# A new order of the first two batches of a cross-attention and quantized feed-forward kernel, with ten products that nobody reads

## The chip, the cores and the metric

The kernel runs on one core of one Trainium2 chip. The metric is the device time of one execution in microseconds (us). The engines are TensorE (PE; its weight loads are shown as PEld), VectorE (DVE), ScalarE (ACT), GpSimd (POOL) and SyncE (SP, which here only issues DMAs); ACT and POOL issue DMAs too.

## What is computed

Eight batches, each with x of 128 channels x 256 positions and a context of the same size. Cross-attention with 16 heads of 8 channels, then a feed-forward layer whose activations and weights are rounded in blocks of 32 that share an exponent.

```python
q = jnp.einsum('oc,bct->bot', Wq, target) + bq[None, :, None]     # target = layernorm(x)
k = jnp.einsum('oc,bcs->bos', Wk, source) + bk[None, :, None]     # source = ctx_2048
v = jnp.einsum('oc,bcs->bos', Wv, source) + bv[None, :, None]
...
dot = jnp.einsum('bhdt,bhds->bhts', q, k) / math.sqrt(HEAD_DIM)
mask = target_mask[:, :, :, None] * source_mask[:, :, None, :]
dot = mask * dot - (1.0 - mask) * NEG
amap = jax.nn.softmax(dot, axis=-1) * mask
out = jnp.einsum('bhts,bhds->bhdt', amap, v)
...
x = x + attention(layernorm(x), ctx_2048, ...)
gate = _mx_linear(x, w_gate); up = _mx_linear(x, w_up)            # x = layernorm(x)
inter = jax.nn.silu(gate) * up
x = x + _mx_linear(inter, w_down)
```

## The kernel before

**Pairs, batches, steps and units.** Eight batches are projected in four pairs (p = 0 to 3, 512 columns each). Attention goes by batches and by steps k: step k does the first pass of batch k (`qk1`, the scores from which the row maximum is taken) and, from step 2 on, the second pass of batch k − 2 (`qk2`, scores with the maximum subtracted, exponentials, products with the values). A step has eight units n. The feed-forward part follows behind the steps.

**The split.** Queries and keys are float32, and score products take bfloat16. So each projection (`masked_projection` on DVE, tile `qk_f`) is split into three bfloat16 parts (`qk_p`): ACT copies the high part (`high_part`), a remainder is subtracted (`remainder`, tile `qk_r`), ACT copies the middle part (`mid_part`), and the low part is subtracted (`low_part`). For pairs 0 and 1 DVE does the subtractions, for pairs 2 and 3 POOL. The parts are gathered by DMAs (`spread`, six for the keys and six for the queries of a pair) into `ks` and `qs`, from which the score products read six rows per head channel. Two more rows of `ks` and `qs` carry the mask ("fill"): DVE and ACT make them in `fill2`, ACT writes them to DRAM (`fill_write`), and POOL (for pair 0) and SP (for the rest) gather them (`fill_rows`). One more carries the negative row maximum as the "shift": TensorE transposes it (`shift_transpose`), ACT copies its high part (`copy_shift(b, 0)`), DVE subtracts (`shift_remainder`), ACT copies the middle part (`copy_shift(b, 1)`), POOL subtracts the lowest part (`shift_lowest`), SP gathers (`shift_rows`). `qk2` of batch b waits for this.

**Values.** The value bias is split by POOL into three rows of bfloat16 (tile `sg` in the profile, `bv_p` and `bv_k` in the code), copied by a DMA from one partition to three, and added by a product of its own at the head of `project_v(p, 0)`; four products with the context follow (`project_v(p, n)`), which ACT scales and copies into `v_s` (`masked_values`).

**What sets the order.** Every engine runs its own list, written out by hand in its block, in order; semaphores tie the lists together. DMAs queue up by the engine that issues them. Before the change, pairs 2 and 3 are projected at the end of step 0 and in the middle of step 1:

```python
PROJ_UNIT = {7: 2, UNITS + 3: 3}
...
if UNITS * k + n in PROJ_UNIT:
    project(PROJ_UNIT[UNITS * k + n])
if UNITS * k + n < V_TILES * PAIRS:
    project_v((UNITS * k + n) // V_TILES, (UNITS * k + n) % V_TILES)
```

The first score product (`qk1(0, 0)`) waits for the gathers of pair 0 and its fill rows; the maximum of a unit (`max_group`, a DVE reduction of 1024 columns) waits for that unit's `qk1`, and `qk1` of a unit waits for the maximum two units earlier, since two PSUM banks alternate.

## Time and profile before

| | us |
|---|---|
| median of 2 timed runs | 233.99 |
| the two runs | 232.78 and 235.21 |
| the profiled execution | 231.4 |
| its span, first to last instruction | 229.5 |

The profile is of one execution. Times in it count from the start of the span. Busy time of an engine is the time in which it works on an instruction. The chain of waits goes back from the last instruction to what released it, and so on to the start. Lines such as L910 are lines of the kernel before.

### The profile page before, as it was taken

The page shows a single profiled execution, that of the slowest core. Times are in us where ns is not written, and L with a number is a line of the kernel's source. Part 1 is how long each engine was busy: PE and PEld are TensorE (multiplying, and loading weights), DVE is VectorE, ACT ScalarE, POOL GpSimd, SP SyncE. Part 2 cuts the span into 40 slices and gives each one's busy share as a digit, 9 for nine tenths or more (in the row PEclk, how much of TensorE's full clock was granted, in tenths as well). Part 3 has the DMA queues.
Part 4 walks back from the last instruction along what each step waited for, and adds up shares of the span by engine and source line. Part 5 has one row for each costly group of instructions (what it writes and reads, how often), then busy time and mean ns, then how long its engine had stood idle before and what let it go on. Part 6 is the DMA issues. An engine that isn't in the chain of part 4 may idle for free.

```text
span 229.5 us, 4093 instructions
## 1 busy us (share of the span) xinstructions
PE 159.8 (70%) x1368; PEld 67.9 (30%) x1368; DVE 193.1 (84%) x346; ACT 128.0 (56%) x250; POOL 148.3 (65%) x183
## 2 busy tenths in 40 slices
PE   1743589862979687885987769774973576687374
PEld 0110234331323232332333222121121134345263
DVE  7486499995999999999899999978548999899840
ACT  3433110663688684695987866964773326525432
POOL 4146017865278769877974549899826577788840
PEclk9999999995899999799999997997699559979979
DMA  5679999952737612101121011201212000000001
GB/s 159 174 177 253 314 219 199 266 169 60 203 82 204 228 29 53 29 26 31 30 54 30 29 27 29 52 8 46 39 51 48 27 0 26 20 3 23 23 26 69
DMA packets 21876, 20.27 MB, mean 88 GB/s; under 512 B 4744, under 2 KB 20512, under 8 KB 21856
## 3 DMA queue, kind: packets, MB, share of 16 engines
q1 hardware_dynamic: 20224, 18.49, 31.4%
q0 software_dynamic: 624, 0.93, 1.5%
q10 hardware_dynamic: 1008, 0.60, 1.4%
q8 instruction: 11, 0.18, 0.3%
q14 instruction: 9, 0.07, 0.1%
HBM read 10.96 MB, written 2.56 MB: 59 GB/s over the span
## 4 chain that ended last, share of the span: by engine, by line
DVE 24%; PE 21%; issue 15%; POOL 12%; DMA 10%; ACT 7%; SPq 5%; ACTq 1%; POOLq 0%
DVE negmax L910 11%; PE o_bank L1256 5%; POOL qk_p L570 4%; ACT probs L774 4%; SPq L295 4%; PE s_bank L1230 3%; DMA den_c<-att_d 3%; PE o_bank L1179 3%; DMA sg<-sg 2%; PE r_bank L1208 2%; DMA att_d<-o_sb 2%; DMA fill_d<-wf 2%; PE r_bank L1304 2%; DVE xn L1024 2%; PE o_bank L1332 2%
## 5 line engine op out<-in xcount | busy, mean ns | idle before, releaser
L910 DVE TENSOR_REDUCE negmax<-r_bank 128x4 f32<-128x1024 f32 x64 | 77.2, 1210 | 5.5 <-PE r_bank L1208 5.3
L774 ACT ACTIVATE probs<-s_bank 128x512 f32<-128x512 f32 x112 | 61.5, 598 | 17.8 <-PE s_bank L1230 17.2
L1230 PE MATMUL s_bank<-qs,ks 64*128 64x256 bf16 x224 | 39.7, 289 | 16.3 <-ACT probs L774 11.8
L1256 PE MATMUL o_bank<-probs,v_s 128*9 128x256 f32 x512 | 43.5, 414 | 6.5 <-ACT probs L774 4.0
L1208 PE MATMUL r_bank<-ks,qs 64*128 64x256 bf16 x256 | 35.7, 299 | 4.8 <-DMA qs<-qk_p 2.6
L1304 PE MATMUL r_bank<-qk_f,x_qt 128*128 128x512 bf16 x64 | 19.3, 446 | 14.0 <-DVE xn L1024 12.7
L1230 PEld LDWEIGHTS s_bank<-qs,ks 64*128 64x128 bf16 x224 | 14.3, 97 | 41.7 <-ACT probs L774 31.5
L501 POOL TENSOR_TENSOR qk_r<-wf,w_am 128x512 f32<-128x512 f32 x12 | 13.3, 1110 | 11.5 <-DVE w_am L957 9.7
L728 ACT ACTIVATE sg<-r_bank 128x512 f32<-128x512 f32 x16 | 9.6, 598 | 16.6 <-PE r_bank L1304 16.6
L1208 PEld LDWEIGHTS r_bank<-ks,qs 64*128 64x128 bf16 x256 | 14.4, 98 | 13.3 <-issue 5.7
L507 POOL TENSOR_TENSOR qk_r<-qk_r 128x512 f32<-128x512 f32 x12 | 15.3, 1277 | 4.0 <-DVE qk_r L1017 4.0
L560 POOL TENSOR_TENSOR cs<-xn,probs 128x512 f32<-128x512 f32 (+1 forms) x8 | 13.4, 1670 | 6.6 <-DVE probs L957 6.6
L509 POOL TENSOR_TENSOR qk_r<-qk_r 128x512 f32<-128x512 f32 x12 | 15.5, 1288 | 0.9
L570 POOL TENSOR_TENSOR qk_p<-probs 128x1024 bf16<-128x1024 fp8e4 (+1 forms) x8 | 15.0, 1870 | 0.6 <-DVE probs L1033 0.6
L1256 PEld LDWEIGHTS o_bank<-probs,v_s 128*9 128x9 f32 x512 | 7.8, 89 | 24.2 <-ACT probs L774 14.0
L512 POOL TENSOR_TENSOR wf<-qk_r,w_am 128x512 bf16<-128x512 f32 x12 | 13.9, 1158 | 0.9
L636 ACT ACTIVATE v_s<-o_bank,sm_col 128x128 f32<-128x128 f32 x16 | 4.6, 367 | 16.2 <-PE o_bank L1179 16.2
L1033 DVE TENSOR_SCALAR probs<-cs 128x1024 fp8e4<-128x1024 f32 x8 | 12.4, 1556 | 1.0 <-POOL cs L560 1.0
L1304 PEld LDWEIGHTS r_bank<-qk_f,x_qt 128*128 128x128 bf16 x64 | 6.1, 106 | 23.6 <-issue 18.5
L735 ACT ACTIVATE qk_p<-s_bank 128x1024 bf16<-128x1024 bf16 x8 | 8.2, 1024 | 6.2 <-PE s_bank L1317 6.0
L1024 DVE TENSOR_TENSOR xn<-sg,r_bank 128x512 f32<-128x512 f32 x16 | 10.5, 679 | 1.2 <-ACT sg L728 1.2
L436 POOL TENSOR_SCALAR var_e<-mv 128x2 f32<-128x2 f32 x4 | 0.8, 192 | 16.6 <-DVE mv L847 16.5
(122 smaller groups left out, 322.6 us busy)
## 6 DMA issues: line engine op xcount, KB each, us to landing
ks<-qk_p SPq DMA_DIRECT2D x23, 128.0 KB, 2.7
qs<-qk_p SPq DMA_DIRECT2D x23, 128.0 KB, 2.7
att_d<-o_sb SPq DMA_DIRECT2D x32, 36.0 KB
xs<-in_x SPq DMA_DIRECT2D x4, 256.0 KB, 4.7
cs<-in_ctx SPq DMA_DIRECT2D x4, 256.0 KB, 4.7
wf<-in_L_ffn_w_gate SPq DMA_DIRECT2D x1, 1024.0 KB, 14.7
wf<-in_L_ffn_w_up SPq DMA_DIRECT2D x1, 1024.0 KB, 18.5
wf<-in_L_ffn_w_down SPq DMA_DIRECT2D x1, 1024.0 KB, 5.3
```

The lines of the kernel that those rows point to most:

```text
L507: gp.tensor_tensor(w_y[:, c % 2, :], w_y[:, c % 2, :], w_m[:, c % 2, :], ALU.add).then_inc(pool_w, 1)
L509: gp.tensor_tensor(w_y[:, c % 2, :], w_y[:, c % 2, :], w_m[:, c % 2, :], ALU.subtract).then_inc(pool_w, 1)
L512: gp.tensor_tensor(blocks(w_q(c)), blocks(w_y[:, c % 2, :]), per_block(w_am[:, c, 2, :]), ALU.mult).then_inc(wq_done, 1)
L560: gp.tensor_tensor(blocks(y_s[:, b % 2, 0:n]), blocks(inter[:, b % 2, 0:n]), per_block(i_am[:, b, 1, 0:n // MXB]), ALU.mult).then_inc(ys_d ...
L570: gp.tensor_tensor(blocks(i_q[:, b % 2, 0:n]), blocks(i_q8[:, b % 2, 0:n]), per_block(i_am[:, b, 2, 0:n // MXB]), ALU.mult).then_inc(iq_do ...
L774: act.activation(probs[:, u % PR, :, :], s_room(b, n, e).rearrange("p (i t) -> p i t", t=T), ACT.Exp, scale=1.0 / SQRT_HD).then_inc(exp_do ...
L910: ve.tensor_reduce(negmax[:, b % 2, th, :, 2 * g:2 * g + 2], r_bank[m % 2][:, :, :].rearrange("p e (i s) -> p e i s", s=S), op=ALU.max, ax ...
L1024: ve.tensor_tensor(inter[:, b % 2, 512 * hf:512 * hf + 512], sg[:, hf, :], r_bank[hf][:, 1, :], ALU.mult).then_inc(inter_done, 1)
L1208: last = pe.matmul(r_bank[m % 2][:, e, S * i2:S * (i2 + 1)], qs[rows, 2 * h4 + i2, cols_of(b, 128, 128 * th)], ks[rows, 2 * h4 + i2, cols_ ...
L1230: last = pe.matmul(s_room(b, n, e)[:, T * i2:T * (i2 + 1)], ks[rows, 2 * h4 + i2, cols_of(b, 128, 128 * sh)], qs[rows, 2 * h4 + i2, cols_o ...
L1256: last = pe.matmul(o_bank[g // 2][32 * j:32 * j + HD + 1, T * (g % 2):T * (g % 2 + 1)], v_s[:, TH * b + sh, H2 * e + 2 * g + i2, :], probs ...
L1304: last = pe.matmul(r_bank[hf][:, i, :], x_qt[:, th, b * C:(b + 1) * C], w[:, th, 512 * hf:512 * hf + 512], start=(th == 0), stop=(th == TH ...
```

## The change

- POOL instead of ACT makes four copies of the fill rows. POOL splits the value bias ahead of its fill gathers instead of behind them.
- POOL instead of DVE does the remainders and low parts of pair 1. For pairs 1 to 3 it goes remainder, low part, for the keys and then the same for the queries; before, it did two remainders and then two low parts for pairs 2 and 3.
- SP loads x of pair 1 ahead of its context, and issues the gathers of pair 1 ahead of the loads of pair 3 instead of behind them.
- TensorE's projection of a pair is parted into `project_k` and `project_q`. The values of pair 0 are projected ahead of the first score product, and those of the other pairs four units earlier than before. Pairs 2 and 3 are projected inside step 0. Ten products with 256 columns, whose result nobody reads (`keep_busy`), stand ahead of the first unit: two ahead of pair 0's query projection, two ahead of pair 1's, six behind it.
- ACT's and DVE's lists follow. On ACT both shift copies of batch 0 stand ahead of pair 3's splits, and in each later step the second shift copy stands one unit later (n = 4 instead of 3).

TensorE ahead of and into the first unit, before (`s_bank` are the projections, `r_bank0<-ks,qs` the score products, `o_bank0` the values, `sg` the bias rows):

```order
L1159 MATMUL s_bank0<-cs,w_t 128x512
L1165 MATMUL s_bank1<-xn,w_t 128x512
L1146 MATMUL r_bank1<-ident,probs 128x128
L1187 MATMUL r_bank1<-ident,mask_rows 128x16
L1159 MATMUL s_bank0<-cs,w_t 128x512
L1165 MATMUL s_bank1<-xn,w_t 128x512
L1208 MATMUL r_bank0<-ks,qs 128x256 x4
L1176 MATMUL o_bank0<-sg 128x512
L1179 MATMUL o_bank0<-w_t,cs 128x128
L1208 MATMUL r_bank1<-ks,qs 128x256 x4
```

And in the changed kernel, where `r_bank0<-cs,w_t` are the products that nobody reads:

```order
L1159 MATMUL s_bank0<-cs,w_t 128x512
L1191 MATMUL r_bank0<-cs,w_t 128x256 x2
L1169 MATMUL s_bank1<-xn,w_t 128x512
L1146 MATMUL r_bank1<-ident,probs 128x128
L1199 MATMUL r_bank1<-ident,mask_rows 128x16
L1159 MATMUL s_bank0<-cs,w_t 128x512
L1180 MATMUL o_bank0<-sg 128x512
L1183 MATMUL o_bank0<-w_t,cs 128x128 x4
L1191 MATMUL r_bank0<-cs,w_t 128x256 x2
L1169 MATMUL s_bank1<-xn,w_t 128x512
L1191 MATMUL r_bank0<-cs,w_t 128x256 x6
L1225 MATMUL r_bank0<-ks,qs 128x256 x4
```

The bias product and four value products moved ahead of the first score product, between the two projections of pair 1.

POOL ahead of step 0, before (`rstd` is the root of the variance of x, `sg` the split of the value bias, `fill_d` the fill rows in DRAM):

```order
L459 MEMSET sg 3x128
L436 TENSOR_SCALAR var_e<-mv 128x2
L438 TENSOR_TENSOR rstd<-var_e,mhalf 128x2
L303 DMA qs<-fill_d 16x8x512 x2
L303 DMA ks<-fill_d 16x8x512 x2
L466 MEMSET v_s 128x256
L436 TENSOR_SCALAR var_e<-mv 128x2
L438 TENSOR_TENSOR rstd<-var_e,mhalf 128x2
L469 CAST sg<-sg 1x128
L471 TENSOR_TENSOR sg<-sg 1x128
L473 CAST sg<-sg 1x128
L475 TENSOR_TENSOR sg<-sg 1x128
```

And in the changed kernel (`wf<-wf` are the copies of the fill rows):

```order
L462 COPY wf<-wf 8x2x256
L463 COPY wf<-wf 8x2x256
L465 COPY wf<-wf 8x256
L466 COPY wf<-wf 8x256
L436 TENSOR_SCALAR var_e<-mv 128x2
L438 TENSOR_TENSOR rstd<-var_e,mhalf 128x2
L470 CAST sg<-sg 1x128
L472 TENSOR_TENSOR sg<-sg 1x128
L474 CAST sg<-sg 1x128
L476 TENSOR_TENSOR sg<-sg 1x128
L479 DMA sg<-sg 3x1x128
L302 DMA qs<-fill_d 16x8x512 x2
```

The bias split moved ahead of the fill gathers, and four copies came in ahead of the first root.

POOL's work on pairs 2 and 3 up to the shift's lowest part (`shift_h`), before:

```order
L442 TENSOR_TENSOR qk_r<-qk_f,qk_p 128x512 x2
L447 TENSOR_TENSOR qk_p<-qk_r,qk_p 128x512 x2
L442 TENSOR_TENSOR qk_r<-qk_f,qk_p 128x512 x2
L447 TENSOR_TENSOR qk_p<-qk_r,qk_p 128x512 x2
L578 TENSOR_TENSOR shift_h<-shift_r,shift_h 16x256
```

And in the changed kernel the part of pair 3:

```order
L442 TENSOR_TENSOR qk_r<-qk_f,qk_p 128x512
L447 TENSOR_TENSOR qk_p<-qk_r,qk_p 128x512
L442 TENSOR_TENSOR qk_r<-qk_f,qk_p 128x512
L447 TENSOR_TENSOR qk_p<-qk_r,qk_p 128x512
L584 TENSOR_TENSOR shift_h<-shift_r,shift_h 16x256
```

Remainders and low parts alternate, and the shift's lowest part still stands behind all of them.

The core of the diff:

```diff
@@ SP
-            load_c(1)
             load_x(1)
             sp.dma_start(w_raw[:, 2, :], wv).then_inc(ld_wv, 16)
+            load_c(1)
             load_mask(1)
...
-            for p in range(2, PAIRS):
-                load_c(p)
-                load_x(p)
-                load_mask(p)
+            load_c(2)
+            load_x(2)
+            load_mask(2)
             spread_pair(1)
+            load_c(3)
+            load_x(3)
+            load_mask(3)
+            sp.wait_ge(fill_wr, 64)
@@ POOL
+            gp.wait_ge(fill_high, 1)
+            gp.tensor_copy(fill2[:, 0, 0:3:2, :], fill2[:, 0, 1:2, :].to_broadcast([B, 2, T])).then_inc(fills, 1)
+            gp.tensor_copy(fill2[:, 1, 3:6:2, :], fill2[:, 1, 1:2, :].to_broadcast([B, 2, T])).then_inc(fills, 1)
+            gp.wait_ge(fill_mid, 1)
+            gp.tensor_copy(fill2[:, 0, 3, :], fill2[:, 0, 4, :]).then_inc(fills, 1)
+            gp.tensor_copy(fill2[:, 1, 2, :], fill2[:, 1, 4, :]).then_inc(fills, 1)
             gp.wait_ge(halves, 1)
             rstd_of(0, 2, 2)
...
+            for i in range(2):
+                remainder(1, i, 3 + i)
+                low_part(1, i, 3 + i)
...
             for p in range(2, PAIRS):
                 for i in range(2):
                     remainder(p, i, 2 * p + i + 1)
-                for i in range(2):
                     low_part(p, i, 2 * p + i + 1)
@@ ACT
-            for i in range(2):
-                high_part(1, i, (kf_done, qf_done)[i])
-                mid_part(1, i)
+            high_part(1, 0, kf_done)
+            mid_part(1, 0)
             masked_values(0)
+            high_part(1, 1, qf_done)
+            mid_part(1, 1)
             masked_values(1)
...
+            for p in range(2, PAIRS):
+                for i in range(2):
+                    high_part(p, i, (kf_done, qf_done)[i])
+                    mid_part(p, i)
+                if p == 2:
+                    masked_values(2)
+                    copy_shift(0, 0)
+                    copy_shift(0, 1)
             masked_values(3)
...
-                    if 0 <= n - SHIFT_UNIT < 2 and 0 <= k - 1 < B:
-                        copy_shift(k - 1, n - SHIFT_UNIT)
+                    if n in (SHIFT_UNIT, SHIFT_UNIT + 2) and 0 <= k - 1 < B:
+                        copy_shift(k - 1, (n - SHIFT_UNIT) // 2)
@@ DVE
+                    if k == 0 and n in (0, 3):
+                        q = 2 + n // 3
+                        ve.wait_ge(ld_x[q], 16)
+                        statistics(2 * q)
+                        statistics(2 * q + 1)
+                        moments(2 * q, 2 * q + 2)
+                    if k == 0 and n in (2, 5):
+                        q = 2 + n // 5
+                        ve.wait_ge(rstd_done, q + 1)
+                        normalised(2 * q)
+                        normalised(2 * q + 1)
+                    if k == 0 and n in (1, 4):
+                        p = 2 + n // 4
                         masked_projection(p, 0, s_bank[0], k_proj, kf_done)
+                    if k == 0 and n in (3, 6):
+                        p = 2 + n // 6
                         masked_projection(p, 1, s_bank[1], q_proj, qf_done)
@@ TensorE
+            def keep_busy(n):
+
+                for _ in range(n):
+                    pe.matmul(r_bank[0][:, 1, 0:256], w_t[:, 0, :], cs[:, 0:256], start=True, stop=True)
+
+            project_k(0)
+            pe.wait_ge(wt_copied, 2)
+            keep_busy(2)
+            project_q(0)
...
-            project(1)
+            project_k(1)
+            for n in range(V_TILES):
+                project_v(0, n)
+            keep_busy(2)
+            project_q(1)
+            keep_busy(6)
...
+                    if k == 0 and n in (1, 4):
+                        project_k(2 + n // 4)
+                    if k == 0 and n in (3, 6):
+                        project_q(2 + n // 6)
+                    if UNITS * k + n < V_TILES * (PAIRS - 1):
+                        project_v((UNITS * k + n) // V_TILES + 1, (UNITS * k + n) % V_TILES)
```

## Rows read from the trace of the kernel before

**Rows 1.** The page: the span, and each engine's busy time.
```profile
span 229.5 us, 4093 instructions
...
PE 159.8 (70%) x1368; PEld 67.9 (30%) x1368; DVE 193.1 (84%) x346; ACT 128.0 (56%) x250; POOL 148.3 (65%) x183
```

**Rows 2.** The chain of waits up to 60 us: start, us, what.
```profile
18.18 0.26 POOL sg L469
...
20.61 5.52 DMA sg<-sg
...
26.27 0.58 PE o_bank L1176
...
41.71 0.42 PE o_bank L1179 x2
...
47.30 0.33 DVE shift_r L919
...
48.67 2.27 POOL qk_r L442 x2
50.94 2.23 POOL qk_p L447 x2
...
53.82 1.79 DMA qs<-shift_h
...
55.65 0.61 PE s_bank L1230 x2
```

**Rows 3.** Timeline to 32 us: start, us, engine, line, operation, idle before and releaser.
```profile
6.11 0.63 ACT L652 ACTIVATE wf<-wf 8x512 bf16<-8x512 bf16 x1
...
7.50 0.73 POOL L438 TENSOR_TENSOR rstd<-var_e,mhalf 128x2 f32<-128x2 f32 x1
...
7.94 0.32 ACTq L611 DMA_DIRECT2D fill_d<-wf  x1
...
10.64 0.63 ACT L622 ACTIVATE qk_p<-qk_f 128x512 bf16<-128x512 f32 x1 [2.78 <-issue]
...
23.83 0.61 PE L1208 MATMUL r_bank<-ks,qs 64*128 64x256 bf16 x4 [2.62 <-DMA qs<-qk_p]
...
24.68 1.22 DVE L910 TENSOR_REDUCE negmax<-r_bank 128x4 f32<-128x1024 f32 x1
...
28.15 2.49 DVE L910 TENSOR_REDUCE negmax<-r_bank 128x4 f32<-128x1024 f32 x2 [2.25 <-PE r_bank L1208]
```

**Rows 4.** Busy time by stretch (granted clock, DMA share and GB/s last).
```profile
24.68:47.62 22.94, 18.84 (x86) 8.88 (x86) 19.93 (x31) 5.99 (x17) 10.53 (x16) 1.00 1.10 247
47.62:56.73 9.11, 4.10 (x29) 2.12 (x29) 6.78 (x9) 4.18 (x10) 6.13 (x6) 0.77 0.24 68
```

**Rows 5.** DMA issues by window (0:4, 4:6.3, 18.6:22.2): size, us to landing.
```profile
sg<-in_L_xattn_bv POOLq DMA_DIRECT2D x1, 0.5 KB, 3.3
...
xs<-in_x SPq DMA_DIRECT2D x1, 256.0 KB, 3.9
...
xs<-in_x SPq DMA_DIRECT2D x2, 256.0 KB, 5.9
```

**Rows 6.** Timeline from 32 us: the key projections of pairs 2 and 3.
```profile
36.94 2.07 PE L1159 MATMUL s_bank<-cs,w_t 128*128 128x512 f32 x2
...
44.10 1.13 PE L1159 MATMUL s_bank<-cs,w_t 128*128 128x512 f32 x2
```

**Rows 7.** Waits between 60 and 175 us: us in total, times, longest.
```profile
ACT shift_h L703 <- DVE shift_r L919: 11.9, 6, 2.7
```

**Rows 8.** Timeline of step 2: a small DVE operation beside POOL and again later.
```profile
65.67 1.27 POOL L509 TENSOR_TENSOR qk_r<-qk_r 128x512 f32<-128x512 f32 x1
...
66.28 0.69 DVE L949 TENSOR_SCALAR w_am<-w_am 128x16 int32<-128x16 int32 x1
...
73.17 0.16 DVE L949 TENSOR_SCALAR w_am<-w_am 128x16 int32<-128x16 int32 x1
```

**Rows 9.** The chain of waits between 100 and 172 us.
```profile
136.46 0.58 ACT probs L774
```

More of the change, by code:

```diff
@@ L664, in _ @@
             mid_part(0, 0)
+            act.wait_ge(mt_done, 1)
+            act.activation(w_t[:, 2, :], r_bank[1][:, 0, 0:C], ACT.Copy).then_inc(wt_copied, 1)
             high_part(0, 1, qf_done)
+            act.activation(sm_col[:, :], r_bank[1][:, 1, 0:B * TH], ACT.Copy).then_inc(smc_done, 1)
             act.wait_ge(lo0_done, 1)
@@ L859, in masked_projection @@
                     ve.wait_ge(ld_tm[p], 16)
+                if p == 3:
+                    ve.wait_ge(r_done, i + 1)
                 ve.scalar_tensor_tensor(qk_f[:, p % 2, i, :], psum[:, :], bias2[:, i:i + 1],
@@ L885, in _ @@
                 statistics(b)
+            moments(2, 4)
+            masked_projection(0, 1, s_bank[1], q_proj, qf_done)
             low_part(0, 0)
-            masked_projection(0, 1, s_bank[1], q_proj, qf_done)
-            moments(2, 4)
             remainder(0, 1)
```

77 lines of the change are left out of this document (17 added, 60 removed).

## The prediction

> **What bounds the kernel now.** I read the page first: the vector engine (DVE) is busy for 193 of 229.5 us, more than any other engine [rows 1]. Then I followed the chain of waits, since a busy share does not say what ends last. It runs through three stretches. Up to 26 us it is a chain of preparations: POOL splits the value bias into three bf16 rows only after it has issued the fill gathers (start 18.18), the copy of those rows is issued at 20.61 and takes 5.52, and TensorE stands in its queue before the bias product until 26.27 [rows 2]. The first score product had run at 23.83; the second stands behind the bias product, so DVE, which had finished its first maximum at 25.9, gets its second only at 28.15, after 2.25 us of nothing [rows 3]. In the second stretch, from the first maximum at 24.68 to the end of the first shift remainder at 47.62, DVE works 19.93 of 22.94 us and idles 3.01, of which that wait is 2.25 [rows 4]. The third stretch is POOL's: the shift remainder ends at 47.62, POOL takes up pair 3's remainders at 48.67 and its low parts at 50.94, only then the shift's lowest part, whose copy starts at 53.82 and lets the first second-pass product start at 55.65 [rows 2]. DVE had nothing to do for the end of that: 6.78 busy of 9.11 us between 47.62 and 56.73 [rows 4]. After 56 us the steps repeat at DVE's pace. So the change, nearly all of which lies ahead of 56 us, is worth what it moves the start at 55.65.
>
> The time of that start is a sum: the first score product (23.83), 0.85 to the first maximum, 19.93 of DVE work, 3.01 of DVE waits, and 8.03 from the shift remainder's end to the second pass. I cost the change on these four.
>
> **The change part by part.** *The amount of DVE work in the second stretch.* In the new order DVE does between its first maximum and the first shift remainder the same 12 maxima, four statistics and moments, four normalisations and four masked projections: they change places, not number. 19.93 stays. Pair 1's remainders and low parts leave DVE before that stretch, where it waits anyway; nothing for it.
>
> *The first score product.* It waits for the last gathered pieces of pair 0's queries. ACT now issues the fill writes without first making four copies: the copies ran from 6.11, the first write was issued at 7.94 and ACT's first split began at 10.64 [rows 3]. POOL makes the copies instead, as soon as DVE has the high part, at about 4.2. The trace has no POOL copy of that form. ACT's own four took 1.83; at POOL's rate of 1.13 for a remainder of 512 columns (2.27 for two) [rows 2] they would take 3.4, two of 512 and two of 256. So the fills are ready between 6.0 and 7.6, and ACT, free at 6.1, issues the first write 0.3 to 1.7 earlier; I take 0.9, near the middle, since a copy has one input where the remainder has two. All of pair 0's splits on ACT and DVE follow from ACT's first split, and the DMAs behind it move as one. With 0.9 the last piece lands so that the product could start at 22.9.
>
> *The dummy products and the bias.* These can push it back. POOL's root of the variance ended at 8.23 [rows 3], the bias chain takes 2.43 to its copy (18.18 to 20.61), which is thus issued at 10.7. It took 5.52 in a full DMA stretch; POOL's first small load took 3.3 in all [rows 2, 5]; I take 4.4, so 15.1. Behind it TensorE now has the bias product and four value products, two dummies, the query projection of pair 1 and six dummies, all ahead of the first score product. What they cost depends on the clock. The granted column stands at 1.00 through this whole stretch [rows 4], but the same projection took 2.07 at 36.94 and 1.13 at 44.10, so I go by durations: 1.2 GHz before about 39 us, 2.4 GHz behind it [rows 6]. Ahead of that rise products had followed each other without a gap for some microseconds; in the new order TensorE runs from 5.7 to about 14 with hardly a gap (projections, two dummies, transposes), so I take the higher level as reached. Then: 15.1, four value products at 0.42 and the bias together 2.0 [rows 2], two dummies 1.1 (half of 1.13 each), projection 1.1, six dummies 3.4: 22.7. That is just inside the 22.9 of the gathers; I take 23.0. Gain on the first term 0.8; bounds 22.2 (fills best, bias at 14) and 29.1 (all at 1.2 GHz: 3.7, 2.1, 2.1 and 6.2 behind 15.1).
>
> *DVE's waits.* The 2.25 goes, since the values of pair 0 lie ahead of the first score product. What is late next is the load of pair 3: SP now issues it behind all twelve gathers of pair 1, whose last waits for POOL's low part. From POOL (four operations of 1.13 and ACT's two of 0.63 between) and the query projection, I estimate the issue at 27; a 256 KB load landed in 3.9 in a quiet stretch and 5.9 in a full one [rows 5], so at 31 to 33. DVE asks for it behind its fourth maximum, about 7.7 behind the first score product, at 30.7. So a wait of 0.2 to 2.2; I take 0.2, the DMA queue being emptier while SP waits. With the other 0.76 of the old waits: 1.0 in place of 3.01, gain 2.0.
>
> *From the shift remainder to the second pass.* Pair 3 still lies ahead of the shift's lowest part on POOL, and ACT now splits pair 3 only behind both shift copies. POOL's four operations now alternate remainder, low, remainder, low; before, two remainders and two low parts ran back to back for 4.50 (48.67 to 53.17) [rows 2]. Each low part now waits for ACT's middle part of the remainder just made: 0.63 (ACT's split of the same form) [rows 3] and two hand-overs of 0.07, twice, 1.54. So 8.03 becomes 9.57, a loss of 1.5. It is covered by nothing: DVE's eight maxima of that step end some 2.3 earlier, as before.
>
> *Sum.* 0.8 + 2.0 − 1.5 = 1.3 us earlier. *The later copy of the shift's second part* (one unit later in every step) costs nothing that I can see: ACT waited 11.9 us in six steps for DVE's shift remainder ahead of this copy, up to 2.7 each [rows 7], and a pair of exponentials, 1.1, fits in. The loads of the feed-forward weights move on SP with the rest; DVE first uses them in the step that has the 2.3 of cover.
>
> The profiled execution took 231.4 (span 229.5 and 1.9 around it), so it would take 230.1. The two timed runs have a median of 233.99, 2.59 above it; I carry that over: **232.7**.
>
> **A rule of the Trainium skill that speaks against it.** In the trace a 16-element DVE operation took 0.69 when it began beside a POOL operation and ended with it (66.97 against 66.94), and 0.16 elsewhere [rows 8]. The Trainium skill, "SBUF — State Buffer", section "SBUF: two separate sides", says that DVE and GpSimd share one pair of ports as an exclusive lock, and that the loser waits for a whole instruction. The trace agrees. What it would do here is a rival, below.
>
> **The rivals.** *A. The clock is still low* when the bias rows land (the dummies do not do what they are put there for). For: for the first 39 us of this profile no product ran at the higher level. Against: those stretches were broken by waits that are now filled. The bias and values then take 3.7, two dummies 2.1, the projection 2.1; if the clock rises ahead of the six, 3.4: 26.4. First term −2.6, waits +2.25 (pair 3's load is then in time), POOL −1.5: 1.9 later, **235.9**, slower than before. It decides once the products ahead of the first score product end behind 24.5, where the terms cancel.
> *B. ACT's freed waits count.* At 136.46, and once more at 121.71, the chain passes from DVE's shift remainder through ACT's copy into the exponentials behind it [rows 9]. With the copy a unit later those exponentials are already done. At most a pair each (1.1): 2.2 more than the forecast, 3.5 in all, **230.5**. Against: DVE is nearly gapless in these steps.
> *C. Pair 3's load takes the wait's place*: it lands at 33 or later, 2.2 us of wait, so that the second term is 0.05: 0.7 later, **234.7**.
> *D. The lock.* POOL's fill copies run beside DVE's subtractions of the same rows; if each holds up one DVE operation, the fills are no earlier than before: 0.9 less, gain 0.4, **233.6**.
>
> **How the numbers follow.** Forecast 0.42, A 0.23, B 0.18, C 0.10, D 0.07. The likeliest is the forecast, 232.7. The range reaches to B with the best first term (22.2: 0.8 more), 229.7, and to A, 236.0; beyond lie the all-low clock (29.1, near 238.6) and gains that I do not see. Two per cent, 4.7 us, is about what a measurement of this kernel can tell from no change; all named cases lie inside it. I leave 0.10 for faster by more, since I cost a new order of four queues from one execution, and 0.04 for slower.
>
> **What would show it.** In the profile of the changed kernel: the first score product at 23.0, with the gathers and not TensorE as its releaser; the projection of pair 1 at about 1.1, not 2.1; no wait of 2 us ahead of DVE's second maximum; POOL's remainders and low parts alternating with gaps of about 0.8 ahead of the shift's lowest part; the second pass at 54.3. It is wrong if the dummies stand between the gathers' end and the first score product, if DVE waits for pair 3's load, or if DVE instead of POOL ends last ahead of the second pass.

## The result, and the profile after

| | before | changed |
|---|---|---|
| median of the timed runs, us | 232.67 (42 runs) | 235.34 (43 runs) |
| lowest and highest | 229.41, 236.15 | 231.78, 238.75 |
| ratio, 95% interval | | 1.0063 (1.0037 to 1.0089) |
| profiled execution (span) | 231.4 (229.5) | 232.97 (231.1) |

The change makes the kernel slower, by 0.6%; 0.6% faster was forecast. The time lies inside the range, on the wrong side of no change. Executions of one kernel spread over about 7 us here; ratios compare the undisturbed executions of both kernels, while medians are of all executions.

The forecast of 232.7 had started from a median of two runs, 233.99. Over 42 runs the kernel before takes 232.67, and the forecast gain of 1.3 us would make 231.4 of it; that the forecast stands no further than 2.6 us from the measured time is luck of its base.

The two traces part and come together again as follows (us from the start of the span):

| | before | changed | difference |
|---|---|---|---|
| first score product | 23.83 | 21.93 | −1.90 |
| first maximum | 24.68 | 22.37 | −2.31 |
| first shift remainder ends | 47.62 | 50.97 | +3.35 |
| second pass starts | 55.65 | 60.59 | +4.94 |
| last maximum starts | 143.00 | 146.81 | +3.81 |
| first SiLU of the feed-forward part | 170.67 | 173.96 | +3.29 |
| end | 229.5 | 231.1 | +1.6 |

So 5.7 us are lost between the first maximum and the first shift remainder, 1.6 on the way to the second pass, and 3.3 come back later. The busy times of those two stretches, which answer to [rows 4]:

```profile
22.37:50.97 28.60, 19.31 (x89) 8.69 (x88) 20.95 (x30) 5.47 (x14) 12.02 (x18) 0.70 0.96 222
50.97:61.67 10.70, 2.64 (x20) 0.88 (x16) 5.35 (x9) 4.18 (x10) 6.23 (x6) 0.50 0.08 20
```

DVE (third pair) is busy for 20.95 of 28.60 us, against 19.93 of 22.94 before: 7.65 us of waits in place of 3.01, and 1.0 more of work. The granted clock is 0.70 and then 0.50. DVE's timeline says which waits (idle before the instruction and its releaser stand last):

```profile
22.37 1.22 DVE L907 TENSOR_REDUCE negmax<-r_bank 128x4 f32<-128x1024 f32 x1 [1.58 <-PE r_bank L1225]
...
32.36 0.75 DVE L835 BATCH_NORM_STATS2 stats<-xs 128x6 f32<-128x256 f32 x2 [3.15 <-DMA xs<-in_x]
...
36.87 1.35 DVE L865 TENSOR_SCALAR xn<-xs,mv,rstd 128x256 f32<-128x256 f32 x2
...
40.39 0.75 DVE L861 SCALAR_TENSOR_TENSOR qk_f<-s_bank,bias,tm_b 128x512 f32<-128x512 f32 x1 [1.04 <-PE s_bank L1169]
...
46.47 2.49 DVE L907 TENSOR_REDUCE negmax<-r_bank 128x4 f32<-128x1024 f32 x2 [2.62 <-PE r_bank L1225]
```

The old wait of 2.25 [rows 3] is gone. In its place stand 3.15 for pair 3's x, 1.04 for its query projection and 2.62 for a score product. The chain of waits (start, us, what), the counterpart of [rows 2], shows what is behind the first and the last of them:

```profile
19.90 0.54 SPq L294
...
26.98 0.61 SPq L294
27.63 0.61 SPq L324
28.28 0.51 SPq L316
...
33.76 0.70 POOL rstd L438
34.46 0.53 POOL tm_c L495
34.99 3.64 POOL tm_c L495 x7
38.63 1.19 POOL qk_r L442
...
43.38 1.13 ACT v_s L642 x4
44.56 0.60 PE o_bank L1180
...
58.10 0.63 POOL shift_h L584
58.74 1.80 DMA qs<-shift_h
60.59 0.61 PE s_bank L1247 x2
```

SP issues twelve gathers of pair 1 (19.90 to 27.6), and only then pair 3's context and x (28.28). POOL's root of the variance of pair 3 waits for DVE's statistics of that x; behind it POOL issues eight loads of mask columns, 4.2 us, and only then takes up pair 2's splits, at 38.6. ACT's masked values of pair 2 (`v_s`) stand behind pair 2's splits in its list, and TensorE's bias product of pair 3 (L1180, at 44.56) waits for them, with DVE's maxima queued behind it.

The order of mask loads, splits and masked values was the same in the kernel before. What differed there is when the values were asked for. In its timeline they came later than now, and the bias product of pair 3, four units further on in the list, waited 0.91 us for them without holding up DVE:

```profile
46.34 1.14 ACT L636 ACTIVATE v_s<-o_bank,sm_col 128x128 f32<-128x128 f32 x4 [1.27 <-PE o_bank L1179]
47.54 0.39 PE L1176 MATMUL o_bank<-sg 3*128 3x512 bf16 x1 [0.91 <-ACT v_s L636]
```

So POOL takes up pair 2 sooner than before (38.6 against 41.9), and it is late only for a product that was moved four units ahead.

### The profile page after: what moved, and what is told of

The parts are those of the page before. It is cut to its first block, busy times and chain, and to the rows that moved or that the text cites. A ratio compares the mean times of both kernels' runs of the same rounds, so it can differ in the third digit from the quotient of the medians.

```text
span 231.1 us, 4134 instructions
## 1 busy us (share of the span) xinstructions
PE 163.5 (71%) x1388; PEld 70.0 (30%) x1388; DVE 190.0 (82%) x342; ACT 127.6 (55%) x246; POOL 155.7 (67%) x191
## 4 chain that ended last, share of the span: by engine, by line
POOL 21%; DVE 18%; issue 17%; PE 13%; SPq 13%; DMA 9%; ACT 6%; ACTq 1%; POOLq 1%
SPq L294 9%; DVE negmax L907 8%; POOL qk_p L576 5%; DMA den_c<-att_d 4%; PE o_bank L1273 4%; PE s_bank L1247 2%; POOL cs L566 2%; DMA att_d<-o_sb 2%; POOL qk_r L442 2%; DMA tm_b<-in_mask_Bx1x_fk 2%; ACT probs L771 2%; POOL tm_c L495 2%; POOL shift_h L584 2%; POOL qk_p L447 1%; PE r_bank L1225 1%
## 5 line engine op out<-in xcount | busy, mean ns | idle before, releaser
L771 ACT ACTIVATE probs<-s_bank 128x512 f32<-128x512 f32 x112 | 62.7, 594 | 20.9 <-PE s_bank L1247 19.8
L1273 PE MATMUL o_bank<-probs,v_s 128*9 128x256 f32 x512 | 42.5, 406 | 5.0 <-ACT probs L771 3.1
L1247 PE MATMUL s_bank<-qs,ks 64*128 64x256 bf16 x224 | 40.3, 289 | 7.8 <-DMA qs<-shift_h 6.1
L1225 PE MATMUL r_bank<-ks,qs 64*128 64x256 bf16 x256 | 32.0, 303 | 11.0 <-DVE negmax L907 10.5
L1321 PE MATMUL r_bank<-qk_f,x_qt 128*128 128x512 bf16 x64 | 18.6, 433 | 12.3 <-DVE xn L1021 11.6
L1247 PEld LDWEIGHTS s_bank<-qs,ks 64*128 64x128 bf16 x224 | 14.9, 97 | 31.2 <-ACT probs L771 16.9
L1225 PEld LDWEIGHTS r_bank<-ks,qs 64*128 64x128 bf16 x256 | 11.0, 98 | 23.8 <-DVE negmax L907 19.9
L635 ACT ACTIVATE qk_p<-qk_r 128x512 bf16<-128x512 f32 x8 | 5.0, 629 | 18.7 <-POOL qk_r L442 17.3
L442 POOL TENSOR_TENSOR qk_r<-qk_f,qk_p 128x512 f32<-128x512 f32 x6 | 7.0, 1175 | 7.7 <-ACT qk_p L628 7.7
L1030 DVE TENSOR_SCALAR probs<-cs 128x1024 fp8e4<-128x1024 f32 x8 | 11.0, 1375 | 1.0 <-POOL cs L566 1.0
```

The lines of the kernel that those rows point to most:

```text
L771: act.activation(probs[:, u % PR, :, :], s_room(b, n, e).rearrange("p (i t) -> p i t", t=T), ACT.Exp, scale=1.0 / SQRT_HD).then_inc(exp_do ...
L1225: last = pe.matmul(r_bank[m % 2][:, e, S * i2:S * (i2 + 1)], qs[rows, 2 * h4 + i2, cols_of(b, 128, 128 * th)], ks[rows, 2 * h4 + i2, cols_ ...
L1247: last = pe.matmul(s_room(b, n, e)[:, T * i2:T * (i2 + 1)], ks[rows, 2 * h4 + i2, cols_of(b, 128, 128 * sh)], qs[rows, 2 * h4 + i2, cols_o ...
L1273: last = pe.matmul(o_bank[g // 2][32 * j:32 * j + HD + 1, T * (g % 2):T * (g % 2 + 1)], v_s[:, TH * b + sh, H2 * e + 2 * g + i2, :], probs ...
L1321: last = pe.matmul(r_bank[hf][:, i, :], x_qt[:, th, b * C:(b + 1) * C], w[:, th, 512 * hf:512 * hf + 512], start=(th == 0), stop=(th == TH ...
```

## The experiments

**Pair 3's loads back ahead of the gathers.**

```diff
@@ SP
             load_mask(2)
+            load_c(3)
+            load_x(3)
+            load_mask(3)
             spread_pair(1)
-            load_c(3)
-            load_x(3)
-            load_mask(3)
```

> The changed kernel with one edit: pair 3's context, x and mask are loaded ahead of pair 1's gathers on SP, as in the kernel before. Theory (the load behind the gathers is what DVE waited 3.15 us for): that wait is gone, the root of the variance of pairs 2 and 3 is done on POOL about 3 us earlier, and the second pass starts 2.6 to 3.2 earlier than 60.59, at 57.4 to 58.0; ratio to the kernel before 0.992 to 0.997, where the changed kernel gave 1.006. Rival (the splits of pair 2 on POOL set the end, behind eight mask loads, and DVE would wait there whatever the load does): the 2.62 us wait ahead of DVE's tenth maximum grows by what the load's wait loses, second pass at 60 to 60.6, ratio 1.004 to 1.008.

Measured: median 230.9 (12 runs; before 232.55), ratio 0.9951 (0.9916 to 0.9987). The second pass starts at 57.12, 3.5 earlier. DVE's timeline in that run:

```profile
29.00 0.74 DVE L835 BATCH_NORM_STATS2 stats<-xs 128x6 f32<-128x256 f32 x2
...
43.00 2.49 DVE L907 TENSOR_REDUCE negmax<-r_bank 128x4 f32<-128x1024 f32 x2 [3.59 <-PE r_bank L1225]
```

The wait for x is gone, and three lines of one engine's queue turn a loss into a gain. The rival has a share: the wait ahead of the maxima of the second batch grew from 2.62 to 3.59. ACT's timeline in the same run shows what the masked values of pair 2 wait for; they follow at once on a split that POOL's remainder releases:

```profile
39.53 0.63 ACT L635 ACTIVATE qk_p<-qk_r 128x512 bf16<-128x512 f32 x1 [1.86 <-POOL qk_r L442]
40.06 1.12 ACT L642 ACTIVATE v_s<-o_bank,sm_col 128x128 f32<-128x128 f32 x4
```

**The mask loads off POOL's path, first try.** The same, and the loop over `tm_c` stands behind the splits of pairs 2 and 3.

> The first experiment, and POOL issues the eight loads of the mask columns for the normalisation behind the splits of pairs 2 and 3 instead of ahead of them. Theory (POOL's late splits of pair 2 make ACT's masked values of pair 2 late, on which TensorE's bias product of pair 3 and so DVE's 2.62 us wait hang): POOL takes up pair 2 some 4 us earlier than in the first experiment, no wait over 1 us is left ahead of the maxima of the second step, and the second pass starts at 54.5 to 55.5; ratio 0.982 to 0.987. Rival (the low clock of TensorE sets that wait): the wait stays over 1.5 us, second pass at 57 to 58, ratio as in the first experiment.

Measured: median 234.29 (12 runs), ratio 1.0037 (0.9992 to 1.0081); second pass at 61.21. Both expectations failed, since the loads had moved from one path to another. From the chain of waits:

```profile
53.41 1.15 POOL qk_p L447
55.09 3.65 POOL tm_c L499 x7
59.38 1.79 DMA qs<-shift_h
```

They now stood between pair 3's last low part and the shift's lowest part: from the shift remainder (47.43) to the second pass it took 13.78 us. The wait ahead of the maxima had fallen to 1.34; the next run takes the loads off both paths.

**Second try: between the two roots.**

```diff
@@ POOL, on top of the early loads
             rstd_of(4, 6, 5)
+            for b in range(B):
+                gp.dma_start(tm_c[:, b, :], ...).then_inc(ld_tc, 16)
             rstd_of(6, B, 6)
-            for b in range(B):
-                gp.dma_start(tm_c[:, b, :], ...).then_inc(ld_tc, 16)
```

> The first experiment (pair 3's loads ahead of pair 1's gathers), and POOL issues its eight loads of the mask columns between the two roots of the variance, where it waits for DVE in any case, and not behind both. The second experiment had put them in front of the shift's lowest part, 3.65 us on the path, so it could not price the splits. Theory (POOL's late splits of pair 2 hold up ACT's masked values, TensorE's bias product and DVE's maxima): the wait of 3.59 us ahead of the maxima of the second batch, as the first experiment has it, falls under 1.4, the first shift remainder ends 1.0 to 2.5 earlier than 47.5, the second pass starts at 54.5 to 56.5; ratio 0.985 to 0.991. Rival (the masked values are late for another reason, TensorE's low clock among them): the shift remainder ends at 47.5 again, ratio 0.993 to 0.997 as in the first experiment.

Measured: median 230.98 (12 runs; before 232.28), ratio 0.9971 (0.9903 to 1.0039). Three rows of it, TensorE's last six unread products, ACT's masked values of pair 2 and DVE's maxima:

```profile
20.05 4.03 PE L1191 MATMUL r_bank<-cs,w_t 128*128 128x256 f32 x12
...
43.02 1.14 ACT L642 ACTIVATE v_s<-o_bank,sm_col 128x128 f32<-128x128 f32 x4 [3.67 <-PE o_bank L1183]
...
45.38 3.49 DVE L907 TENSOR_REDUCE negmax<-r_bank 128x4 f32<-128x1024 f32 x3 [0.73 <-PE r_bank L1225]
```

The masked values now wait for TensorE's own products and no longer for POOL's splits, and DVE's wait is 0.73 instead of 3.59, so the mechanism of the wait is as stated. It brought no time that can be measured, and the ratio lies at the edge of the rival's: in this execution the unread products took 4.03 instead of 2.75 us, the first score product came at 24.01, and waits of 0.78, 1.05 and 1.03 for products in their long form stood elsewhere (a product of one shape takes one of two durations here, such as 1.12 and 2.07 us for a projection). The shift remainder ended at 49.18. A repaired wait and slow products are of the same size here.

**The later shift copy, undone in the changed kernel and done alone in the kernel before.**

```diff
@@ ACT, changed kernel (the other run makes the opposite edit in the kernel before)
-                    if n in (SHIFT_UNIT, SHIFT_UNIT + 2) and 0 <= k - 1 < B:
-                        copy_shift(k - 1, (n - SHIFT_UNIT) // 2)
+                    if 0 <= n - SHIFT_UNIT < 2 and 0 <= k - 1 < B:
+                        copy_shift(k - 1, n - SHIFT_UNIT)
```

> The changed kernel with one edit: ACT copies the shift's second part one unit behind the first, as in the kernel before, and not two. Theory (the 3.3 us that the changed kernel won back between the second pass's start and its end come from this later copy, since ACT no longer waits for DVE's shift remainder with exponentials queued behind): second pass still at 60.6, the stretch from there to the end 2.0 to 3.3 longer, ratio 1.014 to 1.021, ACT's waits ahead of that copy back to about 12 us. Rival (what is won back is slack that a late second pass finds in any case, such as TensorE's higher clock at the tail): the stretch within 0.7 of 170.5, ratio 1.004 to 1.009.

> The kernel before with one part of the change: ACT copies the shift's second part two units behind the first in every step. Theory (as undoing it in the changed kernel has it, where the steps from the third to the eighth took 1.6 us more): the steps come 1.1 to 1.6 us sooner to their end, ACT's 11.9 us of waits ahead of that copy fall under 5, ratio 0.993 to 0.996. Rival (DVE is nearly gapless in these steps and bounds them): ratio 0.998 to 1.002.

Measured: undone, median 236.02 (12 runs; before 232.55), ratio 1.0081 (1.0036 to 1.0125), second pass at 59.80, last maximum at 147.63. Alone, median 231.33 (6 runs; before 232.38), ratio 0.9846 (0.9780 to 0.9913), second pass at 58.49, last maximum at 144.48. ACT's waits for the shift remainder between 60 and 175 us, in the changed kernel, with the copy undone, and alone in the kernel before (three traces):

```profile
ACT shift_h L702 <- DVE shift_r L916: 3.2, 4, 1.1
```
```profile
ACT shift_h L702 <- DVE shift_r L916: 11.5, 6, 3.4
```
```profile
ACT shift_h L703 <- DVE shift_r L919: 3.3, 4, 1.1
```

From the second pass's start to the last maximum it took 87.35 us before and 87.83 with the copy undone; with the late copy 86.22 in the changed kernel and 85.99 in the kernel before. That is 1.4 and 1.6 us for the copy alone, a gain. Over all the profiles whose second pass starts later than 55 us, that stretch takes 86.0 to 88.0 with the late copy and 87.3 to 88.4 with the early one. The two ranges overlap, so the size is good to 1 us at best. The ratio of the undone run (1.0081) can't be told from the changed kernel's 1.0063, and the sign rests on the ratio of the second run. That ratio shows more than was expected (0.993 to 0.996) and more than 1.4 us explain, and it comes from six executions; the medians of all executions lie only 0.5% apart. That ACT's waits fall is shown, the worth in time only roughly. The expectation that all 3.3 come from it failed.

**The alternating order of splits, undone.** For pairs 2 and 3, two high and two middle parts on ACT, two remainders and two low parts on POOL, as before.

> The changed kernel with the old order inside pairs 2 and 3: two high and two middle parts on ACT, two remainders and two low parts on POOL. Theory (remainder, low part, remainder, low part in turn cost 1.54 us of hand-overs to ACT between the shift remainder and the second pass): from the shift remainder to the second pass 8.0 to 8.2 us in place of 9.62, and pair 2's splits end about 1.5 earlier too, so that the masked values come earlier: second pass 1.5 to 3.0 earlier, ratio 0.993 to 1.000. Rival (the clock that falls in the first wait takes it back): second pass within 0.7 of 60.59, ratio 1.003 to 1.009.

Measured: from the shift remainder (51.07) to the second pass (59.10) 8.03 us. That is the old 8.03 again, so the price of the alternation is as the prediction had it. Pair 2's masked values did not come earlier: POOL's splits of pair 2 took 4.6 us instead of 6.1 (39.66 to 44.28, against 38.58 to 44.70), but began 1.1 later in this execution, and then the values waited for TensorE. The median of six runs was 234.86 (before 232.38), which gives no usable ratio.

**The shift's lowest part ahead of pair 3, in the kernel before.**

```diff
@@ POOL, kernel before; the later call leaves batch 0 out
             for p in range(2, PAIRS):
+                if p == 3:
+                    shift_lowest(0)
                 for i in range(2):
                     remainder(p, i, 2 * p + i + 1)
```

> The kernel before with one edit that the change does not have: POOL makes the first shift's lowest part ahead of pair 3's splits, not behind them. Theory (those splits are on the path between the shift remainder and the second pass): the 8.03 us there fall to 3.0 to 3.8, second pass at 50.6 to 51.5, DVE's maxima of the second step then end last; 1.5 to 3.0 us faster, ratio 0.987 to 0.994. Rival (pair 3's splits are late then and hold up what follows): ratio 0.997 to 1.003.

Measured: median 231.92 (12 runs; before 232.38), ratio 0.9954 (0.9917 to 0.9991), less than expected. The stretch falls to 4.19 us (49.63 to 53.82), but from there to the last maximum it took 90.95 us in place of 87.35, so most of this gain was given back on the way. Even so, one operation put elsewhere in the old order gains nearly what the whole change lost.

**Pair 3 split ahead of the shift copies.** On ACT both shift copies of batch 0 move behind pair 3's splits; first with the mask loads behind pair 3, then between the roots.

```diff
@@ ACT, on top of the early loads
                 if p == 2:
                     masked_values(2)
-                    copy_shift(0, 0)
-                    copy_shift(0, 1)
+            copy_shift(0, 0)
+            copy_shift(0, 1)
             masked_values(3)
```

> The second experiment, and ACT makes the high and middle parts of pair 3 ahead of the two shift copies instead of behind them, so that POOL does its four operations of pair 3 while DVE still works on the maxima of the first batch. Theory (the 9.62 us from the shift remainder to the second pass hold POOL's pair 3 on the path): that stretch falls to 3.3 to 4.5 us, second pass at 49 to 51; the maxima of the second step then end last on DVE, so the gain at the end of the run is smaller than the 5 us at the second pass: ratio 0.965 to 0.980. Rival (DVE bounds from the second step on and had the cover anyway): ratio as in the second experiment within 0.3%.

> The experiment before this one, and ACT splits pair 3 ahead of the shift copies. Theory (POOL's pair 3 and the mask loads are all that kept the second pass from following the shift remainder): from the shift remainder's end to the second pass 3 to 4 us, second pass at 49 to 50.5; DVE's maxima of the second step end at 52 to 53, so DVE is what ends last there, and of the 4 us that the second pass comes earlier than with the masks behind pair 3 only 2 to 3 count; ratio 0.962 to 0.970. Rival (something later holds the rest: SP's queue of gathers): ratio 0.970 to 0.977, as with the masks behind pair 3 (0.9755).

Measured: median 226.9 (6 runs; before 232.55), ratio 0.9755 (0.9685 to 0.9824), second pass at 53.85; then median 226.08 (8 runs; before 232.28), ratio 0.9738 (0.9667 to 0.9810), second pass at 50.58. The first still had the mask loads on the path (6.82 us to the second pass, not 3.3 to 4.5). The second took 3.31 us, and its second pass no longer waits for the shift: TensorE's timeline has

```profile
50.18 0.61 PE L1225 MATMUL r_bank<-ks,qs 64*128 64x256 bf16 x4 [1.11 <-DVE negmax L907]
50.58 0.63 PE L1247 MATMUL s_bank<-qs,ks 64*128 64x256 bf16 x2
```

DVE's maxima of step 1 hold TensorE there, as expected, so 3.3 us at the second pass bring little at the end: the two ratios cannot be told apart. With the three edits the new order beats both kernels.

**SP's gathers ahead of the shift rows.** On top of that, SP's list goes pair 2, shift 0, pair 3, shift 1.

> The experiment before this one, and SP issues pair 2's gathers ahead of the first shift rows and pair 3's ahead of the second. Where ACT splits pair 3 early, the chain of waits had twelve gathers on SP (62.6 to 70.3) ahead of the first write of the attention outputs. Theory (that queue delays the normalisation of the first batches and with it all that follows): 1 to 2 us faster than the experiment before this one, ratio 0.956 to 0.965. Rival (the outputs have slack of more than 8 us there, the chain shows only one of several equal paths): same as the experiment before this one within 0.3%.

Measured: median 229.85 (12 runs), ratio 0.9953 (0.9909 to 0.9997), slower than without the edit. Neither theory had this. SP's queue:

```profile
35.87 9.53 SPq L294 DMA_DIRECT2D ks<-qk_p  x6
45.44 3.83 SPq L294 DMA_DIRECT2D qs<-qk_p  x6
49.31 2.11 SPq L376 DMA_DIRECT2D qs<-shift_h  x3
```

The shift rows are issued only at 49.31 to 51.4, and the last took 5.28 us to land instead of 1.8; the second pass starts at 56.13 instead of 50.58. That is the change's own mistake over again: gathers ahead of something that is waited for.

**The fill copies back on ACT.** The four `tensor_copy` on POOL become ACT's four copies again.

> The changed kernel with the four fill copies back on ACT. Theory (they were worth what the sum took, 0.8 to 1 us on the first score product, and the rest of its 1.9 is the order of the preparations): first score product 0.5 to 1.0 later, and nothing else moves, ratio 1.008 to 1.012. Rival (POOL's copies hold up DVE's operations beside them, 0.71 instead of 0.41 each, so that on ACT they cost nothing): first score product within 0.3 of 21.93, ratio 1.004 to 1.008.

Measured: median 236.07 (6 runs; before 232.38), ratio 1.0138 (1.0084 to 1.0192). ACT's first split begins at 10.71 instead of 9.95, the 0.76 that the copies are worth (in the other traces it is 9.56 to 10.39 with the copies on POOL and 10.63 to 11.00 with them on ACT, so this is good to a few tenths). The first score product came 2.45 later, at 24.38, for a reason that neither theory names. (The profiled execution took 239.63, the longest of the six, so these 2.45 are not the price of the copies.) TensorE's last six unread products (each shown as two) and the first score product, in the changed kernel and in this run:

```profile
19.25 2.75 PE L1191 MATMUL r_bank<-cs,w_t 128*128 128x256 f32 x12
21.93 0.39 PE L1225 MATMUL r_bank<-ks,qs 64*128 64x256 bf16 x4
```
```profile
19.05 1.12 PE L1170 MATMUL s_bank<-xn,w_t 128*128 128x512 f32 x2 [2.07 <-DVE xn L866]
20.01 4.44 PE L1192 MATMUL r_bank<-cs,w_t 128*128 128x256 f32 x12
24.38 0.39 PE L1226 MATMUL r_bank<-ks,qs 64*128 64x256 bf16 x4
```

The six took 4.44 us, partly in their long form, and the score product followed at once.

**Without the unread products: all ten, the last six, and ten added to the kernel before.** The calls of `keep_busy` are left out; in the kernel before two are put ahead of the first and eight ahead of the second query projection.

> The changed kernel without its ten products whose result nobody reads. Theory (they raise TensorE's clock ahead of the first query projection, but what they spare there is about what the six last ones add ahead of the first score product, which they released at 21.93): without them the projections ahead of the first score product take 2.07 in place of 1.1, the first score product comes at 21.5 to 22.5 and the ratio stays at 1.003 to 1.009. Rival (the clock that they raise carries the whole first stretch): first score product at 23.0 to 25.0 with the bias product's stretch at the low level, ratio 1.010 to 1.020.

> The changed kernel without the last six of its ten unread products, which stand directly ahead of the first score product. Theory (they gate that product: it followed them without a gap at 21.93, and where TensorE's clock fell in the wait ahead of them they took 3.5 to 4.4 us instead of 2.75 and it came at 23.5 to 24.4): the first score product waits for the gathers alone and comes at 21.3 to 21.9, never at 23.5, and the median of all runs falls by 0.5 to 1.5 us against the changed kernel's 235.3; ratio 1.000 to 1.006. Rival (they hold the clock up for what follows): the products behind the first score product take their long form (key projection 2.07 in place of 1.12), DVE waits 1 to 2 us more by the shift remainder, ratio 1.010 to 1.025, as without all ten.

> The kernel before in its old order, with ten unread products: two ahead of the first query projection, eight ahead of the second, where TensorE waited 5.3 us for the normalised rows. Theory (the unread products by themselves are worth little, since DVE and the gathers, not TensorE, set the old first stretch): first score product within 0.7 of 23.83, DVE's wait of 2.25 still there, since it hangs on the bias rows, ratio 0.995 to 1.003. Rival (TensorE's clock sets more than it seems, since the same kernel ran its first shift remainder at 47.6 in one execution and at 49.6 to 50.4 in others): second pass 1.5 to 3 us earlier than 57, ratio 0.983 to 0.993.

Measured: without ten, median 236.83 (6 runs; before 232.28), ratio 1.0271 (1.0216 to 1.0326). Without six, median 235.8 (12 runs; before 232.5), ratio 1.0110 (1.0064 to 1.0156). Ten in the old order, median 232.36 (12 runs; before 232.5), ratio 0.9963 (0.9914 to 1.0011). Where the first score product is free of the six, it waits for the gathers:

```profile
18.23 2.08 PE L1169 MATMUL s_bank<-xn,w_t 128*128 128x512 f32 x2 [1.00 <-DVE xn L865]
21.74 0.61 PE L1224 MATMUL r_bank<-ks,qs 64*128 64x256 bf16 x4 [1.44 <-DMA qs<-qk_p]
```

That is 0.2 earlier than in the changed kernel, but the products behind it then have their long form (0.61 against 0.39), and the shift remainder ends at 51.08, against 50.97: a draw, not the gain that was expected. The ratio, 1.0110, can't be told from the changed kernel's 1.0063 either. Without all ten the first score product came at 22.19, as the first expectation had it, but the ratio is above both expectations. The second pass starts only 0.8 later (61.39) although the ratio is 2% higher; 2.0 of the 4.0 us by which that span is longer lie in the feed-forward part. By the medians of all executions the ten are worth 0.8% (1.0196 against 1.0115), so what they bring in the new order, and by which path, stays open. In the old order the ten are worth nothing that can be measured, as expected, and the 2.2 us wait for the bias rows stays; the first score product came at 22.86, a little earlier than expected.

**The best order without the six.**

> The three edits that gave 0.9738 (pair 3's loads early, mask loads between the roots, pair 3 split ahead of the shift copies), without the last six unread products. Theory (as for the changed kernel without them): 0.3 to 0.8% faster than with them, ratio 0.965 to 0.972, and a narrower spread than 223.9 to 228.2. Rival (they hold the clock up): 0.980 to 0.990.

Measured: median 226.23 (6 runs, 223.67 to 226.58; before 232.5), ratio 0.9719 (0.9663 to 0.9774). Not to be told from 0.9738.

## Why the prediction was wrong

*The first score product* (forecast 23.0, gain 0.8): right in kind, too small; 21.93 lies below the prediction's lower bound of 22.2. The fill copies took 3.06 us on POOL, where 3.4 was the estimate:

```profile
4.23 1.12 POOL L462 COPY wf<-wf 8x512 bf16<-8x512 bf16 x1 [0.37 <-DVE wf L828]
5.31 0.78 POOL L463 COPY wf<-wf 8x512 bf16<-8x512 bf16 x1
6.04 0.58 POOL L465 COPY wf<-wf 8x256 bf16<-8x256 bf16 x1
6.58 0.58 POOL L466 COPY wf<-wf 8x256 bf16<-8x256 bf16 x1
```

The first write went out at 7.24 and not at 7.94, and the experiment prices the copies at 0.76, where 0.9 was taken. The remaining 1.1 of the 1.9 us come from the rest of the new order ahead of it or from the execution that was profiled: in three more traces with the old order this product came at 22.86 (there with the ten unread products), 23.20 and 23.23 instead of 23.83. No run parts them further. The expected releaser, the gathers, was wrong: the product stood directly behind the unread ones, as the prediction's last paragraph feared.

*Rival D, the lock*: seen, and too small. DVE's three operations beside these copies took 0.71, 0.71 and 0.60; with the copies on ACT, 0.41 each. The Trainium skill, "SBUF — State Buffer", section "SBUF: two separate sides", says that DVE and GpSimd take turns on a shared pair of ports, and these rows agree.

*Rival A, the low clock*: not in the profiled execution (bias product at 14.37 for 0.37, projection 1.12), but it is not dead. In three of ten profiles with the six unread products they took 3.5 to 4.4 us, and the first score product came at 23.5 to 24.4, close to the 24.5 that the prediction named as A's turning point.

*DVE's waits* (forecast 1.0 in place of 3.01; measured 7.65): **this is the step that failed.** The second pass came 6.2 us behind its forecast of 54.3. This term alone gave 6.65 of that, DVE's work, which the prediction had held at 19.93, another 1.0, and the first maximum, 1.5 sooner than forecast, took 1.5 off.

Its first half is rival C, whose price was 2.2. The issue, estimated at 27, was at 28.28, and x was there at 32.36, inside "31 to 33". The wait of 3.15 in place of 0.2 has two equal parts. DVE asked 1.5 us sooner: 30.7 was worked out from a first score product at 23.0; it came at 21.93, and DVE stood there at 29.21. A gain ahead of a wait for a transfer that does not move with it is lost in the wait, one for one. And 0.2, chosen out of bounds of 0.2 to 2.2 because SP's queue "is emptier", takes x as landed at 30.9, which is 1.5 too soon. The early loads, which take out this wait and 3.5 us at the second pass, show that the order of SP's queue was the cause.

The second half was not in the prediction at all: no term followed ACT's masked values of pair 2. They stood behind pair 2's splits before as well, but the change moved the values of pair 3, which need them, four units ahead, and POOL's part of those splits, behind two roots and eight mask loads, did not come ahead as far. The runs with the mask loads moved (1.34, 1.33 and 0.73 in place of 3.59) show that POOL's late splits made this wait. In time they were worth little. The run with pair 3 split ahead and the mask loads behind it has nearly the same first score product as the run with the early loads alone (21.89 and 21.80), and its maxima of the second batch

```profile
42.53 2.49 DVE L907 TENSOR_REDUCE negmax<-r_bank 128x4 f32<-128x1024 f32 x2 [1.33 <-PE r_bank L1225]
```

begin only 0.5 sooner than the 43.00 there, and its shift remainder ends 0.5 sooner (47.03 against 47.50). The rest went into 1.1 us more of DVE work and a wait of 1.04 for pair 3's query projection. DVE's normalisations of pair 3, which now run beside POOL's splits, took 1.98 there. In the changed kernel itself the extra 1.0 of work is partly the same normalisations, 1.35 instead of 0.79.

*From the shift remainder to the second pass* (forecast 9.57): right, in size and in mechanism. POOL's low parts each wait 0.74 for ACT's middle part, as here the first of pair 3:

```profile
53.91 1.15 POOL L447 TENSOR_TENSOR qk_p<-qk_r,qk_p 128x512 bf16<-128x512 f32 x1 [0.74 <-ACT qk_p L635]
```

The stretch is 9.62 here and 9.61 to 9.63 in six experiments that leave this part alone, and 8.03 with the alternation undone.

*The later copy* ("costs nothing that I can see"; rival B up to 2.2): rival B's mechanism holds in so far as ACT's waits fall from 11.9 to 3.3 us and from 11.5 to 3.2; the gain, 1.4 and 1.6 us in two pairs of profiles, is within what the stretch varies by, and only the run in the kernel before is clear of no change.

*What the sum left out.* 2.31 won less 5.66 and 1.59 lost is the 4.94 lost at the second pass. The prediction took a move of the second pass to count in full at the end, and it did not: of the 4.94, 1.1 comes back by the last maximum, 0.5 by the feed-forward part, and 1.7 in that part, which the change does not touch. Its busy times, before and after (granted clock third from the end):

```profile
170.67:229.50 58.83, 36.33 (x212) 21.11 (x210) 45.25 (x82) 23.77 (x40) 37.46 (x34) 0.85 0.09 28
```
```profile
173.96:231.10 57.14, 34.90 (x212) 19.62 (x210) 44.73 (x82) 23.55 (x40) 37.98 (x34) 0.88 0.10 29
```

In all runs it took 57.1 to 59.8 us with the same code, so these 1.7 can belong to the execution; no run tells whether a part of them recurs. The ratio of 1.0063 is some 1.5 us, near the 1.6 by which the two spans differ. Also, the old first stretch is not one number: with the old order of queues up to there the shift remainder ended at 47.62, 47.95 (with the ten unread products), 49.63 and 50.35, and from the first maximum it took 22.94, 22.81, 24.22 and 24.94. The profile that the prediction was built on is at the fast end of these, so the 5.66 lost there are 3.7 to 5.8 against the four, and with the early loads (25.26) the stretch is only 0.3 above the slowest of them.

Still open is what makes TensorE's clock fall in one execution and not in the next, and how much of the changed kernel's 1.04 us wait for pair 3's query projection (2.07 at 38.28) a steady clock would save; no run holds the clock fixed.

## What to carry to other kernels

When an instruction is moved ahead, list for each queue not only what it passes but who asks for the things passed and when; and recompute that moment with the gain in hand, since what comes sooner also waits sooner. A block of loads that nobody needs yet (the eight mask columns) belongs where its engine waits anyway, and neither of the two places tried first was such a place. Filler work that stands directly ahead of the critical instruction costs most exactly when the clock falls, which is what it was put there against; here, though, leaving it out was a draw.

## What the runs showed of the hardware

- A fall of TensorE's clock lengthens whatever is queued there: the six products of 256 columns took 2.75 us at a granted clock of 1.00, and 4.44 at a mean of 0.61 in the run with the fill copies on ACT. There the wait ahead of the projection in front of them had been 2.07 instead of 1.59; no run varies that wait alone. The granted column is no sure sign: it reads 1.00 over the first 15 us of every trace, though in the changed kernel the first key projection took 1.91 us and the next 1.13.
- Two normalisations of 128 x 256 on DVE took 0.78 us, and 1.99 beside POOL's remainder of 512 columns. From the run with all three edits, DVE and POOL:

```profile
27.48 0.78 DVE L865 TENSOR_SCALAR xn<-xs,mv,rstd 128x256 f32<-128x256 f32 x2
...
33.81 1.99 DVE L865 TENSOR_SCALAR xn<-xs,mv,rstd 128x256 f32<-128x256 f32 x2
```
```profile
34.45 1.20 POOL L442 TENSOR_TENSOR qk_r<-qk_f,qk_p 128x512 f32<-128x512 f32 x1
```

- A gather of shift rows landed in 1.8 us on an idle queue and in 5.28 behind twelve gathers on the same queue (SP's list with the gathers ahead of the shift rows).
